# Interleaving the blur of two units on the two column halves of TensorE

## The edit

The two units of a pair (s = 0 and s = 1 of one column group) are blurred together. For each block the s = 0 matmul is followed by the s = 1 matmul, which writes the other partitions of the bank. The pair waits for both exponentials before its first block, and both counts of `bands_done` come with its last block. The two spreads of four units ahead go between the fifth and the sixth block of the pair, the transposes move with the pairs, and the reciprocals' spread and the hidden layers of a pair come at its end. The other engines' programs are not changed.

```diff
-            def blur(n, u, blocks):
-
-                g, s, q = UB * n + u, u % 2, u // 2
+            def blur_pair(n, q, blocks):
+
                 m = NQ * n + q
                 if blocks[0] == 0:
-                    pe.wait_ge(exp_done, g + 1)
-                    if s == 0:
-                        pe.wait_ge(*xt_loaded(n, q))
-                        if m >= 2:
-                            pe.wait_ge(blur_done, m - 1)
-                elif s == 0 and q + 1 < NQ:
+                    pe.wait_ge(exp_done, 2 * m + 2)
+                    pe.wait_ge(*xt_loaded(n, q))
+                    if m >= 2:
+                        pe.wait_ge(blur_done, m - 1)
+                elif q + 1 < NQ:
                     pe.wait_ge(*xt_loaded(n, q + 1))
-                moving = band[:, g % NBAND_BUF].rearrange("p g k o -> p (g k o)")
+                moving = [band[:, (2 * m + s) % NBAND_BUF].rearrange("p g k o -> p (g k o)") for s in range(2)]
                 for j in range(*blocks):
                     lo, hi = max(0, 128 * j - 64), min(128 * NG, 128 * j + 64)
                     out_lo, out_hi = max(0, 64 * (j - 1)), min(64 * NG, 64 * (j + 1))
-                    mm = pe.matmul(low_ps[m % 2][C * s:C * s + C, out_lo:out_hi], xt_sb[:, NG * q + j, s, :],
-                                   moving[:, lo:hi], start=(j == 0), stop=(j == NJ - 1), skip_group_check=True)
-                if blocks[1] == NJ:
-                    mm.then_inc(bands_done, 1)
+                    for s in range(2):
+                        mm = pe.matmul(low_ps[m % 2][C * s:C * s + C, out_lo:out_hi], xt_sb[:, NG * q + j, s, :],
+                                       moving[s][:, lo:hi], start=(j == 0), stop=(j == NJ - 1),
+                                       skip_group_check=True)
+                        if j == NJ - 1:
+                            mm.then_inc(bands_done, 1)
 
             def band_steps(n):
-                for u in range(UB):
-                    g = UB * n + u
-                    blur(n, u, (0, 5))
-                    if g + 4 < UNITS:
-                        spread_a(*divmod(g + 4, UB))
-                    blur(n, u, (5, NJ))
-                    if u == (n == 0):
+                for q in range(NQ):
+                    m = NQ * n + q
+                    blur_pair(n, q, (0, 5))
+                    for g in (2 * m + 4, 2 * m + 5):
+                        if g < UNITS:
+                            spread_a(*divmod(g, UB))
+                    if q == 1 and not is_last(n):
+                        turn_parts(n + 1, 0)
+                    blur_pair(n, q, (5, NJ))
+                    if q == 0:
                         turn_parts(n, 1)
-                    if u == 2 and not is_last(n):
-                        turn_parts(n + 1, 0)
-                    if u % 2:
-                        spread_r(n, u // 2)
-                    if hidden_at(g):
-                        hidden(*hidden_at(g))
+                    spread_r(n, q)
+                    for g in (2 * m, 2 * m + 1):
+                        if hidden_at(g):
+                            hidden(*hidden_at(g))
```

## The computation

```python
# first layer, x: (8, 64, 256, 256)
h = relu(einsum('bchw,co->bohw', x, w1) + b1)            # 32 hidden
ks = relu(einsum('bohw,o->bhw', h, w2[:, 0]) + b2) * 20 + 1
wgt = exp(-gauss_kernel / (2 * (ks / 3) ** 2))           # 9x9 per pixel
wgt = wgt / sum(wgt)
low_freq = sum over the 81 taps of shifted x * wgt
enhanced = x + low_freq
x = (enhanced - mean) / sqrt(var + 1e-5)                 # per channel
# second layer
sf = normalised(einsum('bchw,kc->bkhw', x, Ws) + bs)     # 3x3 per pixel
cf = normalised(mlp(mean(x)))                            # 3x3 per channel
out = sum over the 9 taps of shifted x * cf * sf
x = x + conv3x3(leaky(out), Wc) + bc
```

## Baseline

| | |
|---|---|
| Median of 3 runs | 1010.59 us (1009.6 to 1013.62) |
| Profiled execution | 1011.31 us, span of its slowest core 1009.5 us |
| TensorE busy | 900.3 us (89%) |
| VectorE busy | 852.4 us (84%) |
| GpSimd busy | 745.7 us (74%) |
| ScalarE busy | 431.8 us (43%) |
| Granted TensorE clock, mean per core | 0.963 to 0.970 |

### Profiler output for the unedited kernel

How to read it: one execution, slowest core, us unless ns; L and a number is a source line. 1 busy time by engine, 2 the same in 40 slices (tenths; PEclk the granted TensorE clock), 3 DMA queues, 4 the chain that set the end, 5 groups by cost and what they waited for, 6 DMA issues and landing times.

```text
span 1009.5 us, 18474 instructions; the slowest of 8 cores (1001.9 to 1009.5 us)
## 1 busy us (share of the span) xinstructions
PE 900.3 (89%) x7234; PEld 462.5 (46%) x7234; DVE 852.4 (84%) x1115; ACT 431.8 (43%) x873; POOL 745.7 (74%) x416
## 2 busy tenths in 40 slices
PE   4999999999999999366989898989899899989896
PEld 4888888888888878211222222222222222222222
DVE  3699889999999988678898889888988898898872
ACT  1656777776777777333223222323232322221210
POOL 3357777777777777369788878887978787788770
PEclk9899999999999999666999999999999999999999
DMA  8422232233223111300113131313232223222212
GB/s 207 143 86 86 86 97 86 86 89 94 86 86 96 46 45 44 77 17 1 42 42 84 43 84 43 84 43 77 50 78 49 69 57 71 55 64 63 63 42 63
DMA packets 36896, 71.31 MB, mean 71 GB/s; under 512 B 4701, under 2 KB 21598, under 8 KB 34890
## 3 DMA queue, kind: packets, MB, share of 16 engines
q1 hardware_dynamic: 36522, 69.87, 26.5%
q10 hardware_dynamic: 288, 0.27, 0.1%
HBM read 36.31 MB, written 16.78 MB: 53 GB/s over the span
## 4 chain that ended last, share of the span: by engine, by line
PE 56%; DVE 26%; ACT 8%; issue 7%; DMA 1%; SPq 0%; POOL 0%; DVEq 0%; ACTq 0%
PE bank L530 25%; PE bank L514 13%; PE bank L449 9%; DVE bank L1010 6%; DVE work L1026 4%; PE bank L392 4%; DVE work L1019 4%; ACT work L602 3%; DVE work L821 3%; ACT work L628 2%; PE bank L478 2%; DVE work L802 2%; PE bank L413 2%; DVE work L1010 2%; DMA image<-in_x 1%
## 5 line engine op out<-in xcount | busy, mean ns | idle before, releaser
L530 PE MATMUL bank<-image,l1c 64*64 64x512 f32 x2304 | 313.4, 619 | 12.5 <-DVE work L1026 12.5
L1010 DVE TENSOR_TENSOR work<-bank,image 128x1024 f32<-128x1024 f32 (+1 forms) x231 | 276.3, 1205 | 56.8 <-PE bank L514 56.7
L449 PE MATMUL bank<-work 128*64 128x128 f32 (+1 forms) x2304 | 270.1, 268 | 0.7 <-DVE work L867 0.7
L449 PEld LDWEIGHTS bank<-work 128*64 128x64 f32 x2304 | 231.2, 138 | 18.1 <-issue 1.3
L514 PE MATMUL bank<-work,sel_sf 108*128 108x512 bf16 x585 | 185.9, 400 | 48.4 <-ACT work L693 32.5
L628 ACT ACTIVATE work<-work 128x1024 f32<-128x1024 f32 x128 | 134.2, 1048 | 52.5 <-DVE work L858 50.5
L514 PEld LDWEIGHTS bank<-work,sel_sf 108*128 108x128 bf16 x585 | 35.3, 98 | 258.2 <-issue 166.5
L1210 POOL TENSOR_TENSOR work<-l0c,work 128x1024 f32<-128x1024 f32 x45 | 106.2, 2361 | 30.8 <-PE bank L449 28.9
L530 PEld LDWEIGHTS bank<-image,l1c 64*64 64x64 f32 x2304 | 61.9, 132 | 139.9 <-issue 111.4
L693 ACT ACTIVATE work<-bank 108x1024 bf16<-108x1024 bf16 (+1 forms) x33 | 33.4, 1011 | 208.7 <-PE bank L497 208.7
L1263 POOL TENSOR_TENSOR work<-work 128x1024 f32<-128x1024 f32 (+1 forms) x33 | 77.0, 2332 | 56.6 <-DVE work L1019 56.2
(11 more groups left out here) (121 smaller groups left out, 1102.6 us busy)
## 6 DMA issues: line engine op xcount, KB each, us to landing
work<-image SPq DMA_DIRECT2D x128, 128.0 KB, 2.4
out<-work SPq DMA_DIRECT2D x64, 256.0 KB, 3.2
image<-in_x SPq DMA_DIRECT2D x14, 1024.0 KB, 6.3
work<-in_xt SPq DMA_DIRECT2D x51, 256.0 KB, 3.5
work<-in_xt SPq DMA_DIRECT2D x17, 288.0 KB, 3.8
image<-in_x SPq DMA_DIRECT2D x4, 256.0 KB, 6.8
work<-in_x SPq DMA_DIRECT2D x1, 1024.0 KB, 5.2
l1c<-in_l_const SPq DMA_DIRECT2D x1, 571.5 KB
```

The source lines that it names most:

```text
L449: mm = pe.matmul(low_ps[m % 2][C * s:C * s + C, out_lo:out_hi], xt_sb[:, NG * q + j, s, :], moving[:, lo:hi], start=(j == 0), stop=(j == N ...
L530: mm = pe.matmul(conv_ps[C * h:C * h + C, s, :], wconv_sb[C * s:C * s + C, t, :], E[C * s:C * s + C, r0:r0 + 2, dx:dx + W], start=(t == 0) ...
L1010: dve.tensor_tensor(dst.rearrange("p (r w) -> p r w", w=W), spread.rearrange("p (r w) -> p r w", w=W), E[:, r0:r0 + rows_of(i), dx:dx + W] ...
```

## Timing with the edit

Run time went down by 1.2%.

The changed kernel takes 998.03 us (median of 4 runs, 996.63 to 999.54) against 1010.1 us for the kernel before. The ratio is 0.9876, 95% interval 0.9846 to 0.9907. The forecast was 989 us with a range of 974 to 1004.

The account below looks back on a forecast made before the run. TensorE bounds the first layer, and VectorE after the change: a band falls from 23.67 to 22.3 us, 1.35 us saved times 16 bands is 21.6 us, second layer untouched, giving 989 us, range 974 to 1004.

Parts of the forecast that it names:

- TensorE sets the pace of the first layer: First layer: TensorE is busy 49.04 and 49.03 us of two 50 us stretches, VectorE 45.52 and 45.56.
- The column halves overlap, 60 to 85 ns an instruction: Blur on TensorE: alternating halves cuts 117 ns an instruction to 60 to 85, 4.6 to 8.2 us less work a band.
- the two rows that the forecast built on: Evidence of overlap: second-layer convolution at 136 ns an instruction with four quadrants; eight L428 instructions alternating halves within 0.29 us.
- the 36 ns: Reciprocals' spread (L428): claimed time per instruction, from eight instructions alternating the column halves in 0.29 us.
- VectorE becomes the limit with 3 to 4% of idle time: First layer: VectorE works 21.6 us of each 23.67 us band; a band then takes 22.3 us, saving 1.35.
- The pairwise waits should fit: Waits for both exponentials and two band buffers freed together fit, as TensorE gets slack of several us per pair.
- It ends on the other side if TensorE, with gaps now, is granted the lower clock: Failure case: lower clock eats TensorE's saving; losing 0.5 us per band gives 1019 us; slower by over 0.5%: chance 0.08.

## Looking back

### Why the range held and the reason did not

**The main cause.** The change gains because the two halves' blocks now stand back to back in one stretch of 20 and one of 16 instructions per pair, with other work only between the stretches, and not because the halves alternate. With the stretches kept and the alternation undone the kernel took 994.62 us (ratio to the kernel before 0.9823, 0.9762 to 0.9884); the changed kernel took 998.03 (0.9876, 0.9846 to 0.9907). The version with the halves one after the other, and with the spread of the reciprocals issued five blocks later, took 973.3 us; when other work was put between its two halves again, its blur went from 92 back to 117 ns an instruction and its time to about 1005 us. That the changed kernel gained 12 us and not more has one main cause, a wait that the new order made once per band: with the spread of the reciprocals issued later, so that TensorE no longer waits there, it took 975.17 us.

**"TensorE sets the pace of the first layer": right.** It was 98% busy, and when its work was made dear again (269.2 us of blur instead of 211.3) the kernel went back to nearly its old time, about 1005 us.

**"The column halves overlap, 60 to 85 ns an instruction": right in size, wrong as the source of the gain.** The blur came to 163.5 / 2304 = 71 ns an instruction. At the full clock 20 alternating instructions take 1.21 us from the first start to the last end, as long as ten of one half did in the kernel before (1.20 us). One of the two rows that the forecast built on was misread: the gap of 0.29 us that was to hold eight instructions of the reciprocals' spread (L428) holds five of them and three of the blur's on the chain, and the others had run in among the blur's before. That halves overlap stands, the 36 ns do not. And 224.6 / 2304 = 97 ns were to be had without alternation. The Trainium skill, TensorEngine Tiling (Array Packing), in Key Properties, says that different tiles can load weights and multiply in parallel; the trace agrees with that. The same section says that a change of tiling mode drains the engine. Each stretch of ten or eight in the kernel before had matmuls of another shape beside it, and two more such borders cost time here: ten of the blur, four of the spread of widths (L413), ten and four take 2 x 1.13 + 2 x 0.33 = 2.92 us, and the same 28 as twenty and eight 1.74 + 0.56 = 2.30 us. The reciprocals' spread, which fills 64 columns as the blur does, made no such border in the kernel before: 18 instructions of the blur with its eight among them took 238.68 - 236.72 = 1.96 us, no more than stretches of eight and ten alone (0.91 + 1.13 us). How much of the 0.6 us is the change of mode, and how much that the second half starts while the first is still at work, no run separates.

**"VectorE becomes the limit with 3 to 4% of idle time": the step that failed.** In the changed kernel VectorE was busy 221.4 of 250 us, 11.4% idle, and a band took (294.69 - 202.95) / 4 = 22.94 us where 22.3 was forecast and 23.67 was measured before. Sixteen bands at 0.73 us are 11.7 us, close to the measured gain of 12.1; the forecast had 1.35 us a band. What had been overlooked is in the diff, in the place of the transpose of the reciprocals' parts: it moved behind the whole first pair of a band, right ahead of the spread that needs VectorE's copy of it. TensorE waited there 32.7 us in 16 waits (0.8 us before), then ran, in the band looked at, its next 3.9 us at a granted clock of 0.63, and VectorE waited 38.2 us for TensorE's blur and hidden layer (7.9 us before). With the spread issued five blocks later the kernel took 975.17 us (ratio 0.9646), and VectorE was 97% busy, about the idle share that had been forecast.

**"The pairwise waits should fit": right for the buffers, too wide as a statement.** The pair's wait for both exponentials and the release of two buffers at once cost nothing that shows: with both in place 973 to 975 us were reached. GpSimd did not wait longer either: its waits for a freed buffer, 28.9 us in the first layer before, no longer show. The harm came from another wait that regrouping made, the one on VectorE's copy of the reciprocals.

**"It ends on the other side if TensorE, with gaps now, is granted the lower clock": it happened, though not so far.** Between 80 and 330 us the granted clock fell from 1.00 to between 0.85 and 0.90. With matmuls without use in the wait, and the wait still there, it was 0.93 to 1.00 and the kernel took 981.36 us, 16.7 less. So most of the 22.9 us that the late spread won back had been lost through the clock. The Trainium skill, TensorE: Matmul & The Clock Gate, in Part 1, has the low clock as the default that activity releases; the trace agrees, with hidden-layer matmuls of 1.83 us behind the wait and 1.05 us elsewhere. Why alternation gave nothing on top of the regrouping is only in part shown. It took TensorE's busy time from 233.4 to 205.8 of 250 us, but the wait grew (32.7 us against 21.5 without it), the granted clock fell further (0.85 to 0.90 against 0.93 to 0.97), and a band took 22.9 us either way. The work right behind the wait was slow in both, 4.8 us a band on average with alternation and 4.5 without. With the wait gone, VectorE was 97% busy with alternation and without, and there what alternation saves on TensorE was not needed (975.17 and 973.3 us).

That the forecast time was within 1% is luck, as two errors met: it left out the wait and the clock, and it took VectorE's 21.6 us a band for a floor. Part of these 21.6 us was no work but time in which small operations stood behind GpSimd (the last section); VectorE needed 20.3 us in the changed kernel, and so the kernels with the wait removed could reach 973 to 975 us, well below the forecast.

### What to carry to other kernels

When a change both alternates two streams and regroups them, undo each alone: here the regrouping, fewer and longer stretches of one shape, carried the whole gain. After moving an instruction in an in-order program, look at what now stands directly behind it: a producer and its round trip over another engine want a stretch of independent work between them. And an engine that has just been freed should not be given its idle time in one piece, since TensorE came back from it at the lower clock exactly on the path that others wait for.

### What the runs showed of the hardware that was not expected

Small VectorE operations are not of fixed length. One on 128x32 float32 (L802 before, L803 after) took 1577 ns on average in 80 to 330 us of the trace before, 947 in the one after and 380 without alternation, while another of the same shape (L806 after) took 168; the wide ones did not move (1193 and 1199 ns). Together with L821 this is why VectorE's busy time a band went from 21.6 us to 221.4 / 250 x 22.94 = 20.3 us with no change to its program. The groups of the kernel before, then after, then without alternation:

```profile
L821 DVE TENSOR_TENSOR work<-work 128x32 bf16<-128x32 f32 x21 | 19.9, 948 | 0.0
L802 DVE TENSOR_SCALAR work<-work,cols 128x32 f32<-128x32 f32 x11 | 17.3, 1577 | 0.0
```

```profile
L822 DVE TENSOR_TENSOR work<-work 128x32 bf16<-128x32 f32 x22 | 13.7, 624 | 0.0
L803 DVE TENSOR_SCALAR work<-work,cols 128x32 f32<-128x32 f32 x11 | 10.4, 947 | 0.0
```

```profile
L803 DVE TENSOR_SCALAR work<-work,cols 128x32 f32<-128x32 f32 x11 | 4.2, 380 | 0.0
```

The extra length is GpSimd's. In the trace before, and then in the one after, such an operation starts while a GpSimd instruction runs and ends just behind it, at 251.62 us against 251.58 and at 245.61 against 245.56:

```profile
249.23 2.35 POOL L1210 TENSOR_TENSOR work<-l0c,work 128x1024 f32<-128x1024 f32 x1 [1.18 <-PE bank L449]
249.93 1.69 DVE L802 TENSOR_SCALAR work<-work,cols 128x32 f32<-128x32 f32 x1
```

```profile
243.20 2.36 POOL L1211 TENSOR_TENSOR work<-l0c,work 128x1024 f32<-128x1024 f32 x1
244.74 0.87 DVE L803 TENSOR_SCALAR work<-work,cols 128x32 f32<-128x32 f32 x1
```

So it is for all 33 executions of L802, L818 and L821 between 80 and 330 us of the trace before that start while a GpSimd instruction runs: each ends 35 to 52 ns behind the end of one, whether it took 0.51 or 1.72 us, and the 20 that start while GpSimd is idle take at most 0.18 us. The trace after shows the same for its L803, L819 and L822 (33, at 35 to 52 ns). Not every operation is held: in the trace before L805 and L812 take at most 0.17 us throughout, and the wide L858 keeps its length. No run moved GpSimd's work alone, so this rests on the traces alone.

The other surprise is that matmuls without any use made a kernel 16.7 us faster.
